# Stick-breaking attention with its transposes spread over the step, and 39 expert tiles written out as one row

**Profile.** The page is one execution under the profiler, slowest core; times in us unless marked ns, Lnnn a source line. Parts: engine busy times, 40 slices in busy tenths (PEclk is TensorE's granted clock), DMA queues, the critical chain, the costliest instruction groups (busy, mean ns, idle before and its releaser), DMA issues.

```text
span 1758.3 us, 26924 instructions
## 1 busy us (share of the span) xinstructions
PE 1542.2 (88%) x9156; PEld 962.5 (55%) x9157; DVE 932.1 (53%) x2545; ACT 849.3 (48%) x2043; POOL 417.4 (24%) x287
## 2 busy tenths in 40 slices
PE   3799999874199999569999798899999999999997
PEld 2456565644055555335666555556565656565664
DVE  2467777772011111146656768666666666666642
ACT  1377777651022222125666565555555555555632
POOL 4210221212500000160000134424151515252300
PEclk9899999995599999879999999999999999999998
DMA  5300000008211112125000010000000000000000
GB/s 99 120 1 2 1 1 1 1 2 308 87 36 48 36 48 84 39 81 176 13 13 1 12 49 4 4 4 4 4 4 4 16 4 4 16 16 16 28 12 19
DMA packets 43355, 62.32 MB, mean 35 GB/s; under 512 B 5407, under 2 KB 34533, under 8 KB 43237
## 3 DMA queue, kind: packets, MB, share of 16 engines
q1 hardware_dynamic: 37956, 45.05, 7.6%
q0 software_dynamic: 5280, 15.73, 3.3%
HBM read 39.81 MB, written 18.87 MB: 33 GB/s over the span
## 4 chain that ended last, share of the span: by engine, by line
PE 41%; DVE 9%; issue 4%; ACT 3%; POOL 1%; DMA 0%; ACTq 0%; DVEq 0%; POOLq 0%
PE pair L1956 9%; PE pair L1924 6%; PE pair L1871 5%; PE pair L1840 5%; PE pair L1851 4%; PE pair L1939 3%; PE pair L1891 3%; PE pair L1964 3%; DVE local_prob L1460 2%; DVE xn L1518 2%; ACT local_prob L1634 1%; PE pair L1933 1%; PE pair L1897 1%; DVE sb_w L1477 1%; DVE local_prob L1439 1%
## 5 line engine op out<-in xcount | busy, mean ns | idle before, releaser
L482 DVE TENSOR_TENSOR_SCAN sb_prod<-big,scan_floor 128x128 f32<-128x128 f32 (+3 forms) x256 | 202.4, 855 | 84.8 <-PE pair L620 59.3
L1643 ACT ACTIVATE local_probT<-pair 128x512 f32<-128x512 f32 x192 | 111.4, 593 | 207.7 <-PE pair L1851 206.6
L1634 ACT ACTIVATE local_prob<-local_prob,local_neg_max 128x256 f32<-128x256 f32 (+3 forms) x384 | 190.3, 500 | 22.5 <-DVE local_neg_max L1439 22.2
L1347 POOL TENSOR_TENSOR local_rnorm<-local_norm_sq,half 128x16 f32<-128x16 f32 x32 | 93.2, 2912 | 380.8 <-DVE local_norm_sq L1491 380.8
L1956 PE MATMUL pair<-local_probT,big 128*128 128x512 f32 (+1 forms) x352 | 159.6, 604 | 3.2 <-ACT local_probT L1721 3.2
L1025 PE MATMUL pair<-big,moe_x_inT 128*128 x320 | 151.3, 601 | 7.3 <-ACT moe_x_inT L965 7.3
L935 DVE TENSOR_TENSOR moe_hidden<-pair,moe_act_gate 128x512 f32<-128x512 f32 x40 | 27.7, 692 | 198.4 <-PE pair L1025 198.4
L1851 PEld LDWEIGHTS pair<-ident,local_prob 128*128 128x128 f32 x768 | 86.2, 141 | 69.3 <-issue 53.3
L1851 PE MATMUL pair<-ident,local_prob 128*128 128x128 f32 x768 | 118.3, 281 | 4.4 <-DVE local_prob L1455 2.5
L1460 DVE TENSOR_TENSOR local_prob<-local_prob,local_inv 128x512 f32<-128x512 f32 (+1 forms) x128 | 119.0, 930 | 4.4
L554 ACT ACTIVATE sb_prodT<-pair 128x512 f32<-128x512 f32 x160 | 89.0, 599 | 55.4 <-PE pair L620 55.3
(11 more groups left out here) (228 smaller groups left out, 2765.0 us busy)
## 6 DMA issues: line engine op xcount, KB each, us to landing
big<-w SPq DMA_DIRECT2D x8, 1024.0 KB, 13.9
moe_in<-sb_zero SPq DMA_DIRECT2D x1, 5120.0 KB, 16.5
moe_x_in<-moe_in SPq DMA_DIRECT2D x10, 512.0 KB, 3.8
moe_out<-moe_y_out POOLq DMA_DIRECT2D x10, 512.0 KB, 3.3
big<-w SPq DMA_DIRECT2D x8, 512.0 KB, 12.2
big<-wqkv SPq DMA_DIRECT2D x2, 1536.0 KB, 6.2
big<-w SPq DMA_DIRECT2D x4, 640.0 KB
moe_in<-h SPq DMA_DIRECT2D x4, 512.0 KB, 2.9
```

The costliest lines, as they stand in the source:

```text
L482: dve.tensor_tensor_scan(prod[s % 2][:, qd, 0:w][:, ::-1], keep[s % 2][:, qd, 0:w][:, ::-1], scan_floor[:, N - w:N][:, ::-1], 0.0, ALU.mul ...
L1634: last = act.activation(own, own, ACT.Exp, bias=neg_max[:, a % 2, hd:hd + 1], scale=-1.0, accum_out=sums[:, a % 2, hd:hd + 1])
L1643: act.activation(probT[:, k, :], RING[SLOT["t", no] % 3], ACT.Copy).then_inc(turned_sb, 1)
```

**Old kernel.**

| what | before |
|---|---|
| median of 3 runs | 1757.9 us (1757.11 to 1759.74) |
| the profiled execution | 1759.89 us, its span 1758.3 us |
| TensorE busy | 1542.2 us (88%) |
| VectorE busy | 932.1 us (53%) |
| ScalarE busy | 849.3 us (48%) |
| L482, the scans, x256 | 202.4 us, 855 ns each |
| L554, ScalarE's copies of transposed groups, x160 | 89.0 us, 599 ns each |
| L1025, gate and up matrices, x320 | 151.3 us, 601 ns each |

**Computes.**

```python
def _sb_attention(x, Wq, Wk, Wv, Wo):          # x is (4, 512, 256), 16 heads of 16
    q, k, v = ...                              # x @ W.T, split into heads
    logits = jnp.einsum('bhid,bhjd->bhij', q, k) * scale
    mask = jnp.triu(jnp.ones((n, n), dtype=bool), 0)
    log_z = jnp.where(mask, jnp.float32(-100000.0), jax.nn.log_sigmoid(logits))
    log_beta = jnp.where(mask, jnp.float32(0.0), jax.nn.log_sigmoid(-logits))
    total = jnp.sum(log_beta, axis=-1, keepdims=True)
    re_cum_log_beta = total - jnp.cumsum(log_beta, axis=-1)
    att = jnp.exp(log_z + re_cum_log_beta)
    o = jnp.einsum('bhij,bhjd->bhid', att, v)
    rem = 1.0 - jnp.sum(att, axis=-1)
    o = o + rem[..., None] * v
    ...
    return o @ Wo.T

def _moe_forward(x, moe_router, moe_w13, moe_w2):   # 2048 tokens of 256, 8 experts, top 2, width 512
    router_logits = jnp.einsum('td,de->te', x_flat, moe_router)
    topk_logits, topk_idx = jax.lax.top_k(router_logits, TOP_K)
    topk_weights = jax.nn.softmax(topk_logits, axis=-1)
    ...
    x_sort = x_flat[token_ids_sort]            # rows in the order of their expert
    w13_out = jax.lax.ragged_dot(x_sort, moe_w13, group_sizes)
    gate, up = jnp.split(w13_out, [MOE_DIM], axis=-1)
    hidden = jax.nn.silu(gate) * up
    out_dispatch = jax.lax.ragged_dot(hidden, moe_w2, group_sizes)
    return jnp.zeros_like(x_flat).at[token_ids_sort].add(out_dispatch * w_sort[:, None])
```

**Patch.** In the attention, the sigmoids of a step are issued as two pairs and the transposes and copies as single groups. TensorE's pass becomes: logits of s + 1, group 0 of step s - 1, the projection piece, groups 1 and 2, the weighing of s - 2, group 3. ScalarE's pass becomes: first pair of sigmoids, copy of group 0, second pair, projection piece, copies of groups 1 to 3.

In the experts, the number of tiles is no longer rounded up (39), the hardware loops are gone, and the 39 tiles are written out on every engine with the pipeline running from each tile into the next. Rows are loaded and stored one tile at a time (128 KB), each through a ring of four buffers with one semaphore per buffer. TensorE reads the next expert's number behind the second matrix of the tile before instead of ahead of it.

```diff
 MOE_TILES = (2 * B * N + MOE_E * (P - 1)) // P
-MOE_STEP = 4
-MOE_TILES = -(-MOE_TILES // MOE_STEP) * MOE_STEP
+MOE_RING = 4
...
-                def sigmoid(s):
+                def sigmoid(s, pair):
+                    if s >= STEPS:
+                        return
                     w = (s % S // QUADS + 1) * P
-                    for pair in range(2):
-                        act.wait_ge(logits, 2 * s + pair + 1)
-                        if s >= 2:
...
+                def copy_t(s, k):
+                    if s < 0 or s >= STEPS or k >= groups(s % S // QUADS):
+                        return
+                    no = group_no(s) + k
+                    act.wait_ge(turned, no + 1)
+                    if k == 0 and s >= 2:
+                        act.wait_ge(pv, s - 1)
+                    act.activation(prodT[s % 2][:, k * N:(k + 1) * N], ps_t[no % 2][:],
+                                   ACT.Copy).then_inc(turned_sb, 1)
...
-                sigmoid(0)
+                sigmoid(0, 0)
+                sigmoid(0, 1)
                 for s in range(STEPS + 1):
                     b, p = s // S, s % S
-                    if s + 1 < STEPS:
-                        sigmoid(s + 1)
+                    sigmoid(s + 1, 0)
+                    copy_t(s - 1, 0)
+                    sigmoid(s + 1, 1)
                     if p in AT and b + 1 < B:
                         piece(b + 1, AT.index(p))
-                    if s >= 1:
-                        copy_t(s - 1)
+                    for k in range(1, T):
+                        copy_t(s - 1, k)
...
-                def turn(s):
+                def turn(s, k):
                     i = s % S // QUADS
...
+                    if s < 0 or s >= STEPS or k >= groups(i):
+                        return
+                    no = group_no(s) + k
+                    pe.wait_ge(prods, 4 * s + block_of(i, 4 * k + 3)[0] + 1)
+                    if no >= 2:
+                        pe.wait_ge(turned_sb, no - 1)
...
                     if s + 1 < STEPS:
                         logit(s + 1)
+                    turn(s - 1, 0)
                     if p in AT and b + 1 < B:
                         piece(b + 1, AT.index(p))
                     late = s - OUT_AT
                     if late >= 0 and late % QUADS == 0:
                         project_o(late // S, late % S // QUADS)
+                    turn(s - 1, 1)
+                    turn(s - 1, 2)
                     if 2 <= s < STEPS + 2:
                         weigh(s - 2)
-                    if 1 <= s < STEPS + 1:
-                        turn(s - 1)
+                    turn(s - 1, 3)
 
 
...
-        x_loaded = signal("x_loaded", 16)
...
-        stored = sem("stored")
-        every = [x_loaded, x_ps, x_done, gate_ps, up_ps, gated, hid, hidT_ps, hidT_done, down_ps, y_done]
+        x_loaded, stored = [sem(f"x_loaded{k}") for k in range(K)], [sem(f"stored{k}") for k in range(K)]
+        x_ps, x_done, gate_ps, up_ps, gated, hid = (sem(x) for x in ("x_ps", "x", "gate_ps", "up_ps", "gated", "hid"))
+        hidT_ps, hidT_done, down_ps, y_done = (sem(x) for x in ("hidT_ps", "hidT", "down_ps", "y"))
...
-                with sp.Fori(0, STEPS) as j:
-                    sp.wait_ge(x_ps.sem, x_ps.at(j, 0))
-                    sp.dma_start(x_in[:, :, :], xs_tiles[:, bass.ds(K * j, K), :]).then_inc(x_loaded.sem, 16)
+                for j in range(MOE_TILES):
+                    if j >= K:
+                        sp.wait_ge(x_ps, j - K + 1)
+                    sp.dma_start(x_in[:, j % K, :], xs_tiles[:, j, :]).then_inc(x_loaded[j % K], 16)
...
-                with pool.Fori(0, STEPS) as j:
-                    pool.wait_ge(y_done.sem, y_done.at(j, K))
-                    pool.dma_start(ys_tiles[:, bass.ds(K * j, K), :], y_out[:, :, :]).then_inc(stored, 16)
-                pool.wait_ge(stored, 16 * STEPS)
+                for j in range(MOE_TILES):
+                    pool.wait_ge(y_done, j + 1)
+                    pool.dma_start(ys_tiles[:, j, :], y_out[:, j % K, :]).then_inc(stored[j % K], 16)
+                for k in range(K):
+                    pool.wait_ge(stored[k], 16 * len(range(k, MOE_TILES, K)))
...
+                def hide(j):
+                    dve.wait_ge(gated, j + 1)
+                    dve.wait_ge(up_ps, j + 1)
+                    if j >= 2:
+                        dve.wait_ge(hidT_ps, j - 1)
+                    dve.tensor_tensor(hidden[j % 2][:], ps_up[j % 2][:], act_gate[j % 2][:], ALU.mult).then_inc(hid, 1)
+
+                def copy_y(j):
+                    dve.wait_ge(down_ps, j + 1)
+                    if j >= K:
+                        dve.wait_ge(stored[j % K], 16 * (j // K))
+                    dve.tensor_copy(y_out[:, j % K, :], ps_y[j % 2][:, 0:D]).then_inc(y_done, 1)
+
+                for j in range(MOE_TILES + 1):
+                    if j < MOE_TILES:
+                        hide(j)
+                    if j >= 1:
+                        copy_y(j - 1)
...
-                with pe.Fori(0, STEPS) as j:
-                    def turn_in(u):
-                        pe.wait_ge(x_loaded.sem, x_loaded.at(j, 16))
-                        pe.wait_ge(x_done.sem, x_done.at(j, u))
-                        for c in range(C):
...
-                    expert = []
-                    load_expert(0)
-                    turn_in(0)
-                    for u in range(K):
-                        pe.wait_ge(x_done.sem, x_done.at(j, u + 1))
-                        pe.wait_ge(gated.sem, gated.at(j, u + 1 - 2))
-                        widen(u, 0, ps_gate, gate_ps)
-                        if u + 1 < K:
-                            turn_in(u + 1)
-                        if u >= 1:
-                            turn_hidden(u - 1)
-                        pe.wait_ge(hid.sem, hid.at(j, u + 1 - 2))
-                        widen(u, 1, ps_up, up_ps)
-                        if u + 1 < K:
-                            load_expert(u + 1)
-                        if u >= 1:
-                            narrow(u - 1)
-                    turn_hidden(K - 1)
-                    narrow(K - 1)
+
+                def turn_in(j):
+                    pe.wait_ge(x_loaded[j % K], 16 * (j // K + 1))
+                    if j >= 1:
+                        pe.wait_ge(x_done, j)
+                    for c in range(C):
+                        last = pe.transpose(ps_xT[:, c * P:(c + 1) * P], x_in[:, j % K, c * P:(c + 1) * P], ident[:])
+                    last.then_inc(x_ps, 1)
+
+                def widen(j, expert, part, ps, done):
+                    for c in range(C):
+                        w = W13[:, bass.ds(expert, 1), c, part * MOE_F:(part + 1) * MOE_F]
+                        last = pe.matmul(ps[j % 2][:], x_inT[j % 2][:, c * P:(c + 1) * P],
+                                         w.rearrange("p e f -> p (e f)"), start=(c == 0), stop=(c == C - 1))
+                    last.then_inc(done, 1)
+
+                def turn_hidden(j):
+                    pe.wait_ge(hid, j + 1)
+                    if j >= 1:
+                        pe.wait_ge(hidT_done, j)
+                    for c in range(FCH):
+                        last = pe.transpose(ps_hT[:, c * P:(c + 1) * P], hidden[j % 2][:, c * P:(c + 1) * P], ident[:])
+                    last.then_inc(hidT_ps, 1)
+
+                def narrow(j, expert):
+                    pe.wait_ge(hidT_done, j + 1)
+                    if j >= 2:
+                        pe.wait_ge(y_done, j - 1)
+                    for c in range(FCH):
+                        last = pe.matmul(ps_y[j % 2][:, 0:D], hiddenT[j % 2][:, c * P:(c + 1) * P],
+                                         W2[:, bass.ds(expert, 1), c, :].rearrange("p e f -> p (e f)"),
+                                         start=(c == 0), stop=(c == FCH - 1))
+                    last.then_inc(down_ps, 1)
+
+                def expert_of(j):
+                    return pe.value_load(tile_e[0:1, j:j + 1], min_val=0, max_val=MOE_E - 1)
+
+                turn_in(0)
+                last_expert, expert = None, expert_of(0)
+                for j in range(MOE_TILES):
+                    pe.wait_ge(x_done, j + 1)
+                    if j >= 2:
+                        pe.wait_ge(gated, j - 1)
+                    widen(j, expert, 0, ps_gate, gate_ps)
+                    if j + 1 < MOE_TILES:
+                        turn_in(j + 1)
+                    if j >= 1:
+                        turn_hidden(j - 1)
+                        pe.wait_ge(hid, j)
+                    widen(j, expert, 1, ps_up, up_ps)
+                    if j >= 1:
+                        narrow(j - 1, last_expert)
+                    last_expert = expert
+                    if j + 1 < MOE_TILES:
+                        expert = expert_of(j + 1)
+                turn_hidden(MOE_TILES - 1)
+                narrow(MOE_TILES - 1, last_expert)
 
 
 W1_FULL = (FC - 1) * P
```

(114 more changed lines are left out.)

10 lines of the change are left out of this document (removed).

**Effect.** Faster: a run takes 2.4% less time than it did.

The changed kernel takes 1715.3 us (median of 4 runs, 1712.28 to 1717.05) against 1757.57 us: 42.3 us less, a ratio of 0.9755 with a 95% interval of 0.9738 to 0.9772. Beside two other kernels on another chip it took 1718.18 us against 1757.94, a ratio of 0.9773 (0.9754 to 0.9792). The profiled execution took 1715.08 us, with a span of 1713.4 us against 1758.3.

What follows compares the result with a forecast made beforehand. TensorE was taken to bound both places where the change acts. Experts 24 us, first load and last store 2 and attention 12 sum to 38 us less, so 1720 us, 8 times in 10 between 1707 and 1732.

Steps and rivals of the forecast that it cites:

- Emptying the pipeline: Experts: emptying and refilling the pipeline costs 2.03 us a pass; written out, nine of these go, 18.3 us.
- the fortieth tile: Experts: with the tiles written out, the fortieth tile goes, 5.8 us.
- The register load stays hidden: Experts: the register load behind the second matrix should stay hidden, as at the old pass boundary; no time added.
- The way in which the kernel would have become slower: Experts: register load no longer hidden, each of 39 tiles waits 1 us; with its other half about 1797 us; slower 0.03.
- its other half: Attention: ScalarE's copy of group 0 between the sigmoids delays the second pair and so the scans, 0.6 us in each of 64 steps.
- The first load and the last store: Experts' ends: first load and last store shrink to a quarter, for which 2 us was put, a guess.
- The attention, 12 us: Attention: copies spread under other matmuls end TensorE's bank wait, 11 to 18 us; less what ScalarE takes back, 12 us.
- Steps with four groups are built alike: Attention: four-group steps hold the same wait as three-group ones, so 32 steps x 0.34 = 11 us and some more.
- ScalarE takes part of it back in four-group steps: Attention, four-group steps: sigmoids of 2.07 us, four copies of up to 0.6 and a piece fill nearly 6 us of ScalarE.
- The last batch, where the scans set the pace, gives little: Attention, last batch: no projection pieces, so the scans set the pace and part of the gain is lost; no separate size.
- the sum: Whole kernel: 24 us from the experts, 2 from first load and last store, 12 from the attention, 38 us in all.

**Why the prediction was right, and where its sizes were off.**

The main cause of the gain is the experts' pipeline, which is no longer emptied behind every four tiles: with 39 tiles written out but the pipeline still emptied in nine places, the tiles took 248.0 us instead of 231.5, and the kernel 1732.4 us instead of 1715.3 (on another chip). The fortieth tile, 5.8 us, and the attention, 14.2 us between its first logits and the router, make up nearly all the rest. With only the attention changed the kernel took 17.0 us less than before, with only the experts changed 29.2. 1720 us was forecast, with 1707 to 1732 as the range; 1715.3 came.

- **Emptying the pipeline, 18.3 us, and the fortieth tile, 5.8 us: right.** They were read from a pass of the loop that was longer than its four tiles. The tiles went from 255.5 to 231.5 us, the 24.0 that were forecast, and with the experts' part alone they took 232.7. Not all of the 18.3 is emptying: put back into the written-out form it costs 16.5 us of tile time, and a pass of 25.14 us where the loop's took 25.31; the hardware loop, with its loads of four tiles at once, is worth only the 1.7 us that are left. The waits at the boundary say the same: TensorE stood there 0.79 and 0.56 us for two copies of ScalarE, which within a pass run under the matmuls of another tile.
- **The register load stays hidden: right.** A tile takes 5.81 us with the load in its new place, and TensorE's chain shows no wait there. The way in which the kernel would have become slower, a wait of 1 us in each tile, did not come. Nor did its other half, in which ScalarE's copy of group 0 holds up the second pair of sigmoids and with it the scans by 0.6 us in each of 64 steps. In one step with four groups the second pair did start 0.48 us behind the start of that copy, but the transposes' matmuls stood marked idle for scans 3.8 us in all, against 2.2 us before.
- **The first load and the last store, 2 us: half right.** The tile's first load lands in 2.0 us where the load of four took 3.8, and 2.1 us went ahead of the first tile. The Trainium skill, page DMA: Bandwidth & Descriptors, section Anatomy of one DMA — SWDGE (gpsimd) path, gives a transfer that GpSimd issues a fixed part of about 2.0 us and a part that grows with its size; an estimate from its figures is 2.3 us for 128 KB and 3.2 us for 512 KB. The traces agree roughly: GpSimd's stores land in 2.0 us for one tile and took 3.3 us for four. The last store landed sooner by that, but the end of the experts came 1.0 us later for another reason, told below.
- **The attention, 12 us: the mechanism was right, the size was not.** TensorE stood until ScalarE had copied a group out of one of two PSUM banks. The wait was sized by the 0.34 us that the profile marks as idle, and some more; it is worth more still. Before, the three groups of a step took 2.00 us from the first start to the next logits; spread over the step they take 0.49 + 0.96 = 1.45 us, so 0.55 us of waiting went. The four such steps of a batch became 3.0 us shorter, 0.75 each; about 0.2 of that also came to steps that had no such wait, as told at the end. The Trainium skill, page Perfetto Trace Analysis, section Tensor Engine Instruction (MATMUL, LD_WEIGHTS), says that a matmul's end is estimated and not observed; the trace agrees, in that eight transposes are drawn 1.04 us long where the next matmul starts 0.96 us after they do. So the wait is read from starts.
- **Steps with four groups are built alike: true of the kernel before, but they answer the change otherwise, which was missed.** Before, both kinds stand once, with 1.44 us from the start of the first two groups to that of the third. With the weighing alone moved between groups 1 and 2, the four-group steps lost all that the whole change takes from them (21.04 against 21.03 us for four, 23.11 before), but the three-group steps lost 0.8 of 3.0 us, as ScalarE, with its sigmoids and the projection piece ahead, had not yet copied group 0. With group 0 alone moved ahead of the piece, the three-group steps lost 2.4 of 3.0 us and the four-group steps 0.3 of 2.1, as their fourth group then stands 0.34 us for the copy of group 1. Each move serves one kind of step, and the weighing is worth more: alone it gave 4.0 of the 4.7 us of a whole batch, the early group 0 alone 2.5.
- **ScalarE takes part of it back in four-group steps: right.** The four-group steps gained 0.52 us each against 0.75, and the fourth group still waits 0.26 us for a copy in the step with a value piece.
- **The last batch, where the scans set the pace, gives little: right, within what executions differ by.** Up to the last four-group step of the third batch the attention was 16.1 us ahead of before, at the router 14.2. In another execution with the same attention code it was 17.1 and then 18.6 us ahead. It was not foreseen that a group moved forward meets scans that are not done, or that the output projection waits longer for GpSimd. Both waits stand in the timeline after:

```profile
169.08 0.66 PE L609 MATMUL pair<-ident,sb_prod 128*128 128x128 f32 x4 [1.03 <-DVE sb_prod L466]
...
324.41 2.58 PE L675 MATMUL pair<-sb_w,sb_oT 128*128 128x256 f32 x8 [3.31 <-POOL sb_oT L433]
```

The first comes in an early step of a batch, where group 0 now stands ahead of the output projection and VectorE is still at the scans; that step takes 4.42 us, and 3.37 with group 0 in its old place, where all eight steps of the batch with one or two groups took 28.63 us instead of 30.15. The second is in the last batch: GpSimd normalizes the batch before (7.9 us) and only then makes the product that the projection reads; in the kernel before, the projection stood 0.86 us there. Behind it the granted clock of TensorE fell to half (1.2 GHz) from 325.7 to 329.1 us: the eight matmuls took 2.58 us there and 2.0 at full clock. The kernel before had as long a fall in its last batch, from 335.9 to 339.3 us, so the longer wait is new and the fall is not.

- **Of the sum,** 38 us were forecast and 42.3 measured. The attention held 2 us more and the ends 1 us less; the other 3 us or so lie in stretches whose code did not change and which differ as much from one execution to the next (the router's stretch took 70.1 to 73.4 us over eight profiles). In three of the eight, the profile after among them, TensorE had 3.4 us of its full granted clock in that stretch, and it took 70.1 to 70.3 us; in the others it had none, and the stretch took 72.2 us or more.

**What to carry to other kernels.**

A pipeline that is emptied at the end of each loop pass costs the pass length less the steady length of its tiles, and that difference, read from starts in one pass, can be multiplied out: here 25.31 - 4 x 5.82, nine times, 18.3 us, where 18.2 were found, 1.7 of them the loop's own. Where two banks take turns, look at when the engine that frees them gets to its copies, not only at the order of the engine that waits: moving other work between the groups helps only if the copy can be made in that time. Pulling work forward on the waiting engine also pulls forward its waits, so look for the steps in which its data come late.

**What the hardware showed that was not expected.**

GpSimd's drain at the end of the experts' block took longer with more stores issued. The trace's instructions of that block's end, after and before (count, duration in ns, start in us):

```profile
L794 POOLq DRAIN  x1: 5860/5860/5860, 688.2 to 688.2; - x1
```

```profile
L817 POOLq DRAIN  x1: 3504/3504/3504, 734.7 to 734.7; - x1
```

It took 3504 ns with 10 stores (also in the kernel with the attention's part alone) and 5860 ns with 39 (in all six profiles with the tiles written out). In each case 32 scatters go before, and the drain starts only when the last store, issued at 685.6 us after and landing in 2.0 us, is done. The 29 stores more thus go with 2356 ns more, 81 ns each, but the written-out loop is another difference, and the count alone does not set a drain's length. These are GpSimd's drains at the ends of three other blocks of after, behind 16 transfers, none and 32:

```profile
L183 POOLq DRAIN  x1: 2440/2440/2440, 56.4 to 56.4; - x1
```

```profile
L395 POOLq DRAIN  x1: 1136/1136/1136, 377.1 to 377.1; - x1
```

```profile
L1275 POOLq DRAIN  x1: 5084/5084/5084, 1673.4 to 1673.4; - x1
```

In the kernel before, these three took the same to 8 ns. What sets the length stays open. The other engines wait for the drain of the experts' block (it ends at 694.1 us, and the next instruction of another engine starts at 694.3), and it takes back more than the 1.3 us that the smaller last store gains.

Attention steps with one or two groups that wait for nothing became shorter too: 4.38 us before, 4.18 in after, 4.23 with only the weighing moved, but 4.34 with only group 0 moved. The gain goes with the weighing (matmuls into 32 columns) standing behind transposes instead of behind a projection piece, so that a step changes between narrow and full-size matmuls once less. The Trainium skill, page TensorEngine Tiling (Array Packing), section Key Properties, says that a change of the tiling mode drains TensorE; the 0.15 to 0.2 us of these steps agree with that, though no run changed this alone.
